# Another order of seven block products, the first LayerNorm ahead of a chain of steps, and later places for a refinement

## The edit

- The order of the seven products goes from P1, P6, P2, P5, P7, P3, P4 to P1, P6, P5, P7, P3, P4, P2. The additions and the relus follow it: C11 comes last in place of second. U4 goes to the buffer of P5 and no longer to that of P1, which C11 still has to read.
- x of the first pair is loaded right behind adj, ahead of the weights, which have a semaphore of their own for w1. ScalarE does the sums of both images, then the squares, then the root of the degrees, then the applications. TensorE does the first pair's agg units ahead of step 0 (AHEAD = 2 units), and waits for all the other weights only at P1.
- In later pairs the LayerNorm of the second image starts one step behind that of the first (LN_AT), and its parts have other places in the pairs without steps (LN_AFTER).
- The places of the refinement go from 18, 20, 23, 27, 29, 32, 36 to 24, 26, 29, 33, 35, 38, 42; those of the turn and of the vectors from 54 and 58 to 62 and 65.

```diff
@@ -178,7 +178,7 @@
-        load_adj, load_w = sem("load_adj"), sem("load_w")
+        load_adj, load_w1, load_w = sem("load_adj"), sem("load_w1"), sem("load_w")
         load_xl = [sem(f"load_xl{i}") for i in range(2)]
...
@@ -205,7 +205,7 @@
-        LN_AT = (1, 5)
+        LN_AT = (1, 2)
         FROM_ONE = (v_saved, house_v, sturm_v, vec_v, evac, x1_ready, fin_ready)
...
@@ -231,7 +231,7 @@
-        REFINE_AT, TURN_AT, VECTORS_AT = (18, 20, 23, 27, 29, 32, 36), 54, 58
+        REFINE_AT, TURN_AT, VECTORS_AT = (24, 26, 29, 33, 35, 38, 42), 62, 65
         FIRST_ROUND = WITH_STEPS + 2
...
@@ -249,7 +249,7 @@
         SEVEN_FROM = 0
-        PRODUCTS = [(p, half) for p in ("P1", "P6", "P2", "P5", "P7", "P3", "P4") for half in range(2)]
+        PRODUCTS = [(p, half) for p in ("P1", "P6", "P5", "P7", "P3", "P4", "P2") for half in range(2)]
         UNITS7 = [("agg", j, 0) for j in range(2)] + [("hid", j, q) for j in range(2) for q in range(NB)]
...
@@ -306,19 +306,27 @@
         S_TURNS = [(n, half) for half in range(2) for n in (1, 2, 3, 4)]
-        ADDS = [(name, half) for name in ("U2", "C11", "U4", "U3", "C22", "C12", "C21") for half in range(2)]
+        ADDS = [(name, half) for name in ("U2", "U4") for half in range(2)]
+        ADDS += [(name, half) for half in range(2) for name in ("U3", "C22")]
+        ADDS += [(name, half) for name in ("C12", "C21", "C11") for half in range(2)]
         LAST_OF = {"U2": "P6", "C11": "P2", "U4": "P5", "U3": "P7", "C22": "P7", "C12": "P3", "C21": "P4"}
-        FINS = [(name, half) for name in ("C11", "C22", "C12", "C21") for half in range(2)]
+        FINS = [(name, half) for name in ("C22", "C12", "C21", "C11") for half in range(2)]
         ADD_AT = {a: n for n, a in enumerate(ADDS)}
...
-        def placed(steps, share):
-
-            filled = beside(steps, share, WORK7)
+        AHEAD = AT7["hid", 0, 0]
+
+        def work_of(first):
+
+            return [part for part in WORK7 if first > 0 or part[0] >= AHEAD]
+
+        def placed(steps, share, work):
+
+            filled = beside(steps, share, work)
             tau = 65.0 / steps
-            total, done = sum(size for _, _, size in WORK7), 0
+            total, done = sum(size for _, _, size in work), 0
             ready, first, last = {}, {}, {}
-            for i, m, size in WORK7:
+            for i, m, size in work:
                 done += size
...
@@ -328,7 +336,7 @@
             free, evicted = 0.0, {}
-            for i in range(NU7):
+            for i in sorted(last):
                 free = evicted[i] = max(ready[i], last[i] * tau + 2.5, free) + 0.65
...
@@ -336,7 +344,7 @@
                 start = max(free, evicted[AT7["agg2", 1, 0 if n == 1 else 1]])
-                free = start + 1.45
+                free = start + 1.3
                 turned.append(min(int(max(start - 3.2, 0) // tau), needed[n]))
...
@@ -377,12 +385,6 @@
             sp.dma_start(adj_sb[:, :, :], adj.rearrange("(b p) n -> p b n", p=P)).then_inc(load_adj, 16)
-            for dst, src in ((w1, g_w1), (w2, g_w2), (w3, g_w3), (v1, s_w1)):
-                sp.dma_start(dst[:, :, :], src.rearrange("(b p) n -> p b n", p=P)).then_inc(load_w, 16)
-            sp.dma_start(v2[:, :], s_w2).then_inc(load_w, 16)
-            sp.dma_start(c1[:, :], s_b1.rearrange("(p o) -> p o", o=1)).then_inc(load_w, 16)
-            sp.dma_start(c2[:, :], s_b2.rearrange("(o n) -> o n", o=1).to_broadcast([P, F])).then_inc(load_w, 16)
-
...
@@ -397,6 +399,11 @@
             load(xl, load_xl, 0)
+            for dst, src, landed in ((w1, g_w1, load_w1), (w2, g_w2, load_w), (w3, g_w3, load_w), (v1, s_w1, load_w)):
+                sp.dma_start(dst[:, :, :], src.rearrange("(b p) n -> p b n", p=P)).then_inc(landed, 16)
+            sp.dma_start(v2[:, :], s_w2).then_inc(load_w, 16)
+            sp.dma_start(c1[:, :], s_b1.rearrange("(p o) -> p o", o=1)).then_inc(load_w, 16)
+            sp.dma_start(c2[:, :], s_b2.rearrange("(o n) -> o n", o=1).to_broadcast([P, F])).then_inc(load_w, 16)
             load(xres, load_xr, 0)
...
@@ -513,9 +520,9 @@
                 c11, c12, c21, c22 = (hid2_block(c, half) for c in ("C11", "C12", "C21", "C22"))
-                dst, a, b = {"U2": (u2, p1, u2), "C11": (c11, p1, c11), "U4": (p1, u2, p5), "U3": (u2, u2, c22),
-                             "C22": (c22, u2, p5), "C12": (c12, p1, c12), "C21": (c21, u2, c21)}[name]
-                after = {"U2": None, "C11": None, "U4": "C11", "U3": "U4", "C22": "U3", "C12": "U4", "C21": "U3"}[name]
+                dst, a, b = {"U2": (u2, p1, u2), "C11": (c11, p1, c11), "U4": (p5, u2, p5), "U3": (u2, u2, c22),
+                             "C22": (c22, p5, c22), "C12": (c12, p5, c12), "C21": (c21, u2, c21)}[name]
+                after = {"U2": None, "C11": None, "U4": "U2", "U3": "U4", "C22": "U3", "C12": "U4", "C21": "U3"}[name]
                 pool.wait_ge(evac, done7(pair) + AT7[LAST_OF[name], half, 0] + 3)
...
@@ -523,16 +530,17 @@
                 ln_minus_mean(0, j)
+            for j in range(2):
                 ln_scale(0, j)
             for (first, last, steps, share), k0 in zip(GROUPS, FIRST_STEP):
-                pool_turns = placed(steps, share)[2] if seven(first) else [[]] * steps
+                pool_turns = placed(steps, share, work_of(first))[2] if seven(first) else [[]] * steps
                 with pool.Fori(first, last) as t:
...
                             if s == 0:
-                                pool.wait_ge(load_w, 16 * 7)
-                            for n, half in S_TURNS[2 * s:2 * s + 2]:
+                                pool.wait_ge(load_w, 16 * 6)
+                            for n, half in S_TURNS[4 * s:4 * s + 4]:
                                 sum_of_weights(n, half)
...
@@ -572,11 +580,14 @@
                 for n in range(len(ADDS)):
-                    if more and n % 4 == 0 and n < 8:
-                        ln_minus_mean(pair + 1, n // 4)
-                    if more and n % 4 == 2 and n < 8:
-                        ln_scale(pair + 1, n // 4)
+                    if more and n == 0:
+                        for j in range(2):
+                            ln_minus_mean(pair + 1, j)
+                    if more and n == 2:
+                        ln_scale(pair + 1, 0)
                     add_products(pair, n)
+                if more:
+                    ln_scale(pair + 1, 1)
...
@@ -606,9 +617,6 @@
         def _(act):
-
-            act.wait_ge(deg_ready, 1)
-            act.activation(small[:, 3, :], small[:, 2, :], ACT.Sqrt).then_inc(deg_root, 1)
...
@@ -682,12 +690,19 @@
             for j in range(2):
-                for part in LN:
-                    part(0, j)
+                ln_sums(0, j)
+            for j in range(2):
+                ln_squares(0, j)
+            act.wait_ge(deg_ready, 1)
+            act.activation(small[:, 3, :], small[:, 2, :], ACT.Sqrt).then_inc(deg_root, 1)
+            for j in range(2):
+                ln_apply(0, j)
+            for i in range(AHEAD):
+                evacuate7(0, i)
...
                 if seven(first):
-                    early_events, late_events, _ = placed(steps, share)
+                    early_events, late_events, _ = placed(steps, share, work_of(first))
                     with act.Fori(first, last) as t:
...
@@ -749,8 +764,8 @@
-            LN_AFTER = {0: [(0, 0)], 3: [(1, 0)], 4: [(0, 1)], 5: [(2, 0)], 7: [(1, 1)], 9: [(2, 1)]}
-            FINS_AFTER = {9: [0, 1], 11: [2], 12: [3], 13: [4, 5, 6, 7]}
+            LN_AFTER = {0: [(0, 0)], 1: [(0, 1)], 3: [(1, 0)], 4: [(1, 1)], 6: [(2, 0)]}
+            FINS_AFTER = {9: [0], 10: [1], 12: [2, 3], 13: [4, 5, 6, 7]}
...
@@ -763,10 +778,12 @@
                         finish(pair, n)
+                    if more and i == AT7["P2", 1, 0]:
+                        ln_apply(pair + 1, 1)
                     if norms and i == AT7["agg2", 1, 1]:
...
                         act.activation(nrm[:, 1, :], nrm[:, 0, :], ACT.Sqrt).then_inc(z_root, 1)
-                    if not more and i == AT7["P4", 1, 0]:
+                    if not more and i == AT7["P2", 1, 0]:
                         normalise(0, 0)
...
@@ -1446,6 +1463,8 @@
                     pe.wait_ge(turn_s, n + {"P5": 1, "P6": 2, "P7": 3, "P4": 4}[stage])
+                if (stage, j) == ("P1", 0):
+                    pe.wait_ge(load_w, 16 * 6)
                 if (stage, j) == ("P6", 0):
...
@@ -1476,11 +1495,13 @@
-            pe.wait_ge(load_w, 16 * 7)
             pe.wait_ge(w_ready, 1)
+            for i in range(AHEAD):
+                work7(0, i, 0, SIZE7.get(UNITS7[i][0], 4))
+            pe.wait_ge(load_w1, 16)
             for (first, last, steps, share), k0 in zip(GROUPS, FIRST_STEP):
                 bl = blocks(k0)
-                work_beside = beside(steps, share, WORK7 if seven(first) else WORK)
+                work_beside = beside(steps, share, work_of(first) if seven(first) else WORK)
                 part_of = work7 if seven(first) else work
...
```

## The computation

```python
h = jnp.maximum(_layernorm(x, axis=-1), 0.0)
# layer 0, with W = adj * adj: three times (features @ weights, then W @ that)
h0 = relu(W @ (h @ W1))            # 256 -> 512
h0 = relu(W @ (h0 @ W2))           # 512 -> 1024
x = x + W @ (h0 @ W3)              # 1024 -> 256
# layer 1: spectral, with the eigenvectors U of the normalised Laplacian of adj
h = jnp.maximum(_layernorm(x, axis=-1), 0.0)
deg = jnp.sum(A, axis=0) + jnp.sum(A, axis=1) - jnp.diagonal(A)
_, U = jnp.linalg.eigh(L_norm)     # L_norm from deg and A = adj
agg = jnp.einsum('mn,bnd->bmd', U.T, h)
out = relu(agg @ W1s + b1) @ W2s + b2
x = x + jnp.einsum('nm,bmd->bnd', U, out)
```

## The kernel as it stood

| what | value |
|---|---|
| time, median of 3 runs | 2367.23 us (2366.72 to 2367.36) |
| profiled execution, its time | 2365.93 us |
| its span | 2364.1 us |
| PE (TensorE matmul) busy | 2297.2 us, 97% |
| DVE (VectorE) busy | 2011.3 us, 85% |
| ACT (ScalarE) busy | 1104.8 us, 47% |
| POOL (GpSimd) busy | 1103.9 us, 47% |
| mean granted TensorE clock | 0.999 |

### Profiler output for the unedited kernel

The page is one execution under the profiler, slowest core; times in us unless marked ns, Lnnn a source line. Parts: engine busy times, 40 slices in busy tenths (PEclk is TensorE's granted clock), DMA queues, the critical chain, the costliest instruction groups (busy, mean ns, idle before and its releaser), DMA issues.

```text
span 2364.1 us, 44376 instructions
## 1 busy us (share of the span) xinstructions
PE 2297.2 (97%) x11052; PEld 1881.5 (80%) x11052; DVE 2011.3 (85%) x10270; ACT 1104.8 (47%) x2582; POOL 1103.9 (47%) x1780
## 2 busy tenths in 40 slices
PE   5999999999999999999999999999999998999999
PEld 3778777777788777777877778887788887889998
DVE  6999999999999888777788889799999997447776
ACT  3454554545555444544444444444444443244554
POOL 4445454444455555555444465445555444243332
PEclk9999999999999999999999999999999999999999
DMA  2000000000000000000000000000000001014443
GB/s 101 28 28 10 27 19 27 27 28 27 28 27 14 24 27 27 28 18 27 27 28 27 27 27 27 27 10 27 27 27 27 27 27 36 18 50 138 132 133 108
DMA packets 90009, 89.82 MB, mean 38 GB/s; under 512 B 5376, under 2 KB 89088, under 8 KB 89856
## 3 DMA queue, kind: packets, MB, share of 16 engines
q1 hardware_dynamic: 89856, 88.23, 11.7%
HBM read 54.66 MB, written 33.55 MB: 37 GB/s over the span
## 4 chain that ended last, share of the span: by engine, by line
PE 72%; DVE 15%; ACT 4%; issue 4%; POOL 3%; SPq 0%; DMA 0%; POOLq 0%; ACTq 0%; DVEq 0%
PE ps L1462 57%; PE ps L1640 10%; PE ps L1376 2%; DVE A L878 2%; POOL hid2T L522 2%; DVE A L882 2%; DVE xrow_sb L887 1%; ACT squares L616 1%; PE ps L1650 1%; ACT root_s L618 1%; DVE prods L915 1%; ACT hid2T L676 1%; PE ps L1587 1%; DVE sc L896 1%; DVE ps L930 1%
## 5 line engine op out<-in xcount | busy, mean ns | idle before, releaser
L1462 PE MATMUL ps<-w,hid2T 128*128 128x256 f32 x2048 | 473.6, 381 | 20.8 <-ACT hid2T L676 20.5
L1462 PEld LDWEIGHTS ps<-w,hid2T 128*128 128x128 f32 x2048 | 375.0, 190 | 86.4 <-ACT hid2T L676 33.2
L464 POOL COPY Eb<-sc 128x1 f32 (+1 forms) x254 | 47.3, 186 | 528.5 <-DVE v L903 292.8
L1462 PE MATMUL ps<-agg2T,w 128*128 128x256 f32 x1024 | 242.2, 379 | 0.0
L1462 PE MATMUL ps<-hid2T,xin 128*128 128x256 f32 x1024 | 239.0, 380 | 1.6 <-POOL adjT L500 1.6
L1462 PE MATMUL ps<-weightT,hid 128*128 128x256 f32 x1024 | 234.2, 379 | 0.0
L1462 PE MATMUL ps<-w,aggT 128*128 128x512 f32 x512 | 231.2, 592 | 0.0
L1075 DVE RECIPROCAL ps<-ahead 128x40 f32<-128x40 f32 (+1 forms) x768 | 217.9, 329 | 0.1
L1462 PEld LDWEIGHTS ps<-weightT,hid 128*128 128x128 f32 x1024 | 190.1, 191 | 33.1 <-issue 10.7
L1462 PEld LDWEIGHTS ps<-hid2T,xin 128*128 128x128 f32 x1024 | 190.1, 190 | 27.6 <-ACT h2T L669 1.9
L1462 PEld LDWEIGHTS ps<-agg2T,w 128*128 128x128 f32 x1024 | 188.5, 190 | 25.1
(11 more groups left out here) (369 smaller groups left out, 5494.1 us busy)
## 6 DMA issues: line engine op xcount, KB each, us to landing
xl<-in_x_dram SPq DMA_DIRECT2D x64, 256.0 KB, 2.9
xr<-in_x_dram SPq DMA_DIRECT2D x64, 256.0 KB, 2.9
x_dram<-xr SPq DMA_DIRECT2D x64, 256.0 KB, 2.3
xin<-x_dram SPq DMA_DIRECT2D x64, 256.0 KB, 2.8
out_dram<-xin SPq DMA_DIRECT2D x64, 256.0 KB, 2.2
w<-in_L_gnn_W_dram SPq DMA_DIRECT2D x1, 2048.0 KB, 10.1
w<-in_L_gnn_W_dram SPq DMA_DIRECT2D x1, 1024.0 KB, 11.4
w<-in_L_gnn_W_dram SPq DMA_DIRECT2D x1, 512.0 KB, 3.7
```

Source lines behind the costliest of these rows:

```text
L464: pool.tensor_copy(Eb[:, bass.ds(k, 1)], sc[:, 4:5])
L1462: ins = pe.matmul(dst, a, b, start=start, stop=stop)
```

## On the chip

Faster: a run takes 1.8% less time than it did.

The kernel after the change took 2324.68 us (median of 4 runs, 2324.07 to 2326.68) where the kernel before took 2367.3 us; the ratio is 0.9822, with a 95% interval of 0.9805 to 0.9839. The profiled execution took 2324.16 us, its span is 2322.4 us.

The account below looks back on a forecast made before the run. The prediction took a chain through ScalarE to bound the start and TensorE, busy 97% of the span, the rest. Its terms 6 + 14 + 8 summed to 28 us saved, giving 2339 us, range 2329 to 2354.

Parts of the forecast that it names:

- The start: First pair: x loaded behind adj brings the square of step 0 from 27.07 to near 20.5 us, saving about 6 us.
- The waits for relus: Third product of the pairs: P2 between blocks and their use removes 14 of TensorE's 20.5 us of relu waits.
- The refinement: First turn of Z: six parts later, the 6.9 us wait for VectorE and the slow stretch behind it go, 8 us.
- The strongest way to slower: 21 pairs beside steps: GpSimd's additions a step late, TensorE waits 2 us each, 42 us, giving 2381; slower given 0.04.

## Afterwards

### Why the prediction was wrong, point by point

The main cause: the change took away waits in three separate places, and each was worth more than forecast. Put back separately, the start costs 12.7 us (forecast 6), the refinement's places 10.7 us (forecast 8), and the order of the products together with the places of the LayerNorm parts 18.5 us (forecast 14). The sum is 41.9 us, where the whole change measured 42.6 us (2367.3 to 2324.68 us) and the forecast was 28 us. Each of these differences is uncertain by about 1 us, for the runs of the kernel after spread over 2.6 us. That the sum is so close is in part luck: the 18.5 us hold 5.1 us in pairs 4 to 10, where the change gained only 0.3, and lack 3.7 and 3.0 us in pairs 1 to 3 and 18 to 20. No kernel was run with the old assumed duration of an addition (1.45 us) besides, which would be needed for those.

1. **The start, forecast 6 us and worth 12.7, is the step that failed: the forecast took the steps behind the first square as unchanged.** It said that with x loaded first, the LayerNorms early and two products ahead of the steps, the square of step 0 starts about 6 us earlier and the steps follow it directly. Right were the chain (x, the LayerNorms on ScalarE, the square of step 0) and that TensorE could do two products ahead of the steps. The square was forecast at 20.5 us and came at 18.64, before the change at 27.07: 8.4 us, not 6. Of this, chance is a part, as in eight kernels with these two products ahead it started between 18.47 and 20.76 us. I had given each of the two products the 3.78 us that one took before; together they took 5.18, so the matmul for the step's row started at 17.67 us. The part that the forecast did not have lies behind the square. The change also runs GpSimd's eight sums of weights in two steps instead of four. With the old start the first eleven steps took 72.74 us, with the new one 69.58, another 3.2 us: a step in which such a sum begins just ahead of VectorE's scaling takes 7.05 instead of 6.0 us, and with the old start TensorE also waits 1.6 us for the last sum. With the sums alone spread over four steps again the kernel took 2332.81 us, 8.1 us more: longer steps, and 4.2 us in which TensorE waited for the last sum, with the granted clock at the lower level (1.2 GHz) for 6.8 us around the end of that wait. The diff has that line, and the prediction gave it no price. The two products ahead of the steps, which the prediction counted as part of the gain, are worth nothing that shows by themselves: with them back beside the steps the first pair ended 0.2 us earlier and the kernel took 2325.96 us, within the spread of the runs.

2. **The waits for relus, forecast 14 us of 20.5, were worth more.** The forecast said that TensorE waits for finished blocks, and that product P2, placed between these blocks and the third product g3, takes the wait away. Both are right. Three things were off. First, the cause named was half of it. With the order alone put back the kernel took 2332.02 us, only 7.3 us more, and seven of 28 waits came back; with the LayerNorm places alone 2328.15 us, 3.5 us more; with both 2343.18 us, 18.5 us more. In pairs 11 to 17 either of the two is enough to take the wait away; in pairs 24 to 29 the new order alone takes most of it (0.8 of 7.8 us come back with the old LayerNorm places), the new places alone under half (4.4 of 7.8 us come back with the old order). The new order gives GpSimd 3.5 us more before the blocks are needed, the new places take 1.5 us of LayerNorm scalars out from between its additions. Of the 18.5 us, though, 5.1 us in pairs 4 to 10 are no such waits: there VectorE's scaling of each step, held by GpSimd, took 27.7 us instead of 22.4. Second, a wait costs more than its idle time. Pairs 11 to 17 each waited 0.34 to 0.36 us before the change and became 0.6 us shorter; the rest is in the busy time, 432.5 us before and 430.6 after for the same 1,960 instructions at full granted clock. Third, I held back a third of the waits because VectorE sets the pace in the first pairs; yet pairs 1 to 3 became 4.6 us shorter, of which 1.1 us is chance in the trace after.

3. **The refinement, forecast 8 us, was worth 9.2 us in the trace and 10.7 us when it alone was put back.** The step was right: the wait of 6.9 us went, for VectorE's scalings did not depend on the products, and so did the slow matmuls behind it, 3.46 instead of 4.80 us for 16 of them. No wait came at the end of the last pair, where only three parts are left for saving U. It was a little undersized because more matmuls than those 16 ran at the lower clock: in the last two pairs the same 620 matmul instructions were busy for 141.8 us before the change and 139.5 after. With the old places put back, a wait of 6.8 us was followed by 10 us with a mean granted clock of 0.73 and 37 matmul instructions, where the next 10 us had 48.

4. **The strongest way to slower did not happen.** This was that GpSimd's additions, with block C11 last, come a step late and TensorE waits 2 us in each of the 21 pairs beside the steps. C11 was never waited for; TensorE has no wait for a relu in any pair. What the change did lose lies elsewhere: in pair 23 an application of the LayerNorm now stands ahead of a saved join (a result for the reflectors) in ScalarE's program, TensorE waits 2.8 us there, and pairs 21 to 23 together are 1.9 us longer. Most of that is the 3.4 us at the lower clock behind the wait: in two kernels with the same wait and the clock at its full level, these pairs were 1.7 us shorter. With the old LayerNorm places they were 3.0 us shorter, but pairs 30 and 31 4.1 us longer, where ScalarE then waited 8.9 us for VectorE's norms.

5. **The range was too narrow on the side of more gain.** All three terms came out too small, the terms of different stretches add up, and the range allowed 10 us below the forecast of 2339 us where the three together missed by 14.3 (2324.68 us).

Two explanations that I tried on the way fell. One was that the assumed duration of an addition (1.45 or 1.3 us), by which relus are placed beside the steps, carried the gain: alone it moved the time by 1.4 us (2326.12 us), within the spread of the runs. It matters with the old order, where 2332.02 became 2343.46 us, most of it in pairs 1 to 3: there TensorE waited 1.9 to 2.0 us for a relu in each pair, each time followed by 3.4 us at the lower clock. In the kernel before, with the same assumed duration, these pairs had waits of 1.5 us and none of the low clock; why they differ stays open. The other was that the first pair is bound by TensorE's work, or else by the bare chain of the steps: it was bound by that chain as GpSimd's sums lengthened it.

### What to carry to other kernels

When an engine at 97% waits briefly and often for one producer, look for everything that stands between the producer's operations, not only for the order of the consumer: here moving 1.5 us of small scalar work from between additions took the same waits of seven pairs away as another order of seven products, and undoing either alone cost 3.5 and 7.3 us, where undoing both cost 18.5. Price every line of a diff that moves work beside a chain, and follow the chain past its first link. When single parts are put back, compare the stretches and not only the totals: two totals can agree with the gain at different places. A fixed place in one engine's program for a result of another (a root, a saved join) is a wait as soon as the rest gets faster; after a gain, look at the next such place.

### What the runs showed of the hardware

- **GpSimd holds an operation of VectorE.** VectorE's scaling qn of 128x2 elements takes 0.22 us, and 1.26 us when GpSimd has just begun an operation on 128x512 elements. Timeline of the kernel after, 20.8 to 22.5 us, and the same instruction 14 us later:

```profile
21.13 1.26 POOL L507 TENSOR_TENSOR xin<-w 128x512 f32<-128x512 f32 x1
21.16 1.26 DVE L929 TENSOR_SCALAR qn<-qcol,sc 128x2 f32<-128x2 f32 x1
```

```profile
35.28 0.22 DVE L929 TENSOR_SCALAR qn<-qcol,sc 128x2 f32<-128x2 f32 x1
```

  The two begin 0.03 us apart and end 0.03 us apart, and the 1.05 us are the difference between a step of 7.05 and one of 6.0 us. All 17 of its 128 instances that took over 0.4 us began inside such a GpSimd operation and ended 0.02 to 0.03 us behind it. The steps of the second half have the same instruction for 128x1 elements, and it never takes longer, though 51 of the 126 began inside a GpSimd operation too (duration ns min/median/max):

```profile
L929 DVE TENSOR_SCALAR qn<-qcol,sc x128: 215/220/1262, 21.2 to 745.1; 128x2 f32<-128x2 f32 x128
L996 DVE TENSOR_SCALAR qn<-qcol,sc x126: 201/205/207, 750.2 to 1365.6; 128x1 f32<-128x1 f32 x126
```

  The Trainium skill, "SBUF — State Buffer", SBUF: two separate sides, says that the port pair which GpSimd and VectorE share is an exclusive lock: whichever starts first has it for its whole instruction, and a VectorE operation of a two-port mode on the other side fully blocks. The trace agrees: an instruction of 0.22 us took 1.26 us and ended with the GpSimd operation of 1.26 us. "Advanced Engine Details and Errata" of the Trainium skill, VectorE Performance Modes, says that this mode wants the most major dimension of source and destination that is not 1 to be even in both, or odd, over 1 and equal. The trace agrees here too: the form of two elements is held, that of one is not.

- **A wait costs more than its idle time.** With 0.34 to 0.36 us of idle time in each of the pairs 11 to 17, a pair took 0.6 us longer, and the same 1,960 matmul instructions of these pairs were busy for 432.5 us instead of 430.6. In pairs 24 to 29, with six waits of 5.3 us together, it was 354.4 instead of 352.0 us. The granted clock was full in all of these stretches. Over the whole kernel the difference is 7.6 us, of which 2.3 lie in the last two pairs, where the clock was lower before the change. The Trainium skill, "Perfetto Trace Analysis", Identifying the Most-Contended Engine, says that matmul occupancy is no good measure of the distance to the limit, since the instructions are pipelined; this case agrees, for a part of the gain lay inside the busy time.

- **The low clock does not follow each idle stretch of a size.** The kernel after and the kernel that differs from it only in the assumed duration of an addition both have the wait of 2.8 us in pair 23. In the profiled execution the first had 3.4 us at the lower of the two clock levels (1.2 GHz) behind it, the second none (start and end, us, busy of PE, PEld, DVE, ACT, POOL with their instructions, granted clock, DMA share, GB/s; in this order):

```profile
1551.00:1555.00 4.00, 3.57 (x9) 2.89 (x10) 4.00 (x11) 0.46 (x3) 0.00 (x0) 0.60 0.48 131
```

```profile
1551.00:1555.00 4.00, 1.25 (x6) 0.98 (x6) 4.00 (x14) 2.08 (x5) 1.24 (x5) 1.00 0.04 7
```

  The kernel with the two products back beside the steps had 6.8 us at the lower level with the same wait, and waits of 1.9 to 2.0 us in pairs 1 to 3 of another kernel were followed by 3.4 us of it each. The waits of 6.9 and 6.8 us were followed by 6.8 and 10.2 us of it.
